# Decoder layer on one core: batch 0's norms, router, top-k rounds and score products put in another order

**Profile.** How to read it: one execution, slowest core, us unless ns; L and a number is a source line. 1 busy time by engine, 2 the same in 40 slices (tenths; PEclk the granted TensorE clock), 3 DMA queues, 4 the chain that set the end, 5 groups by cost and what they waited for, 6 DMA issues and landing times.

```text
span 241.0 us, 4069 instructions
## 1 busy us (share of the span) xinstructions
PE 219.3 (91%) x1373; PEld 159.2 (66%) x1382; DVE 186.5 (77%) x568; ACT 120.5 (50%) x213; POOL 94.7 (39%) x99
## 2 busy tenths in 40 slices
PE   7999997879987798899899999998998999999991
PEld 2554674735554365677665777776566999889980
DVE  5199689999978939999989679999986778572123
ACT  2444356789886926014877356369554220213100
POOL 8400028649041904422461254359552065121621
PEclk9999999999999979999999999999999999999997
DMA  4799100000000012300001023000000600006001
GB/s 139 249 356 287 50 8 16 23 0 3 0 3 0 7 31 61 150 0 3 1 16 31 3 85 157 3 0 1 3 0 2 220 22 4 0 2 241 3 0 44
DMA packets 12207, 13.39 MB, mean 56 GB/s; under 512 B 2445, under 2 KB 11418, under 8 KB 11674
## 3 DMA queue, kind: packets, MB, share of 16 engines
q1 hardware_dynamic: 12186, 13.13, 17.3%
HBM read 11.18 MB, written 1.09 MB: 51 GB/s over the span
## 4 chain that ended last, share of the span: by engine, by line
PE 44%; DVE 5%; ACT 4%; issue 3%; POOLq 0%; POOL 0%; ACTq 0%; DVEq 0%
PE MU L1320 10%; PE MG L1320 9%; PE MU L1333 4%; PE MG L1333 4%; PE AV L1277 3%; PE SA L1333 3%; PE ST L1262 3%; ACT wgu_expo_silu L637 2%; PE AV L1302 2%; PE AV L1157 2%; PE SA L1243 2%; DVE negm L899 1%; PE SA L1157 1%; PE AV L1353 1%; DVE work L824 0%
## 5 line engine op out<-in xcount | busy, mean ns | idle before, releaser
L637 ACT ACTIVATE wgu_expo_silu<-ST,cexp 128x512 f32<-128x512 f32 x64 | 40.5, 687 | 13.5 <-PE ST L1262 13.5
L472 POOL TENSOR_TENSOR wd_hid<-hid,cb 128x512 f32<-128x512 f32 x20 | 25.4, 1288 | 46.2 <-DMA cb<-comb_dram 25.0
L899 DVE TENSOR_REDUCE negm<-SA 128x2 f32<-128x512 f32 x64 | 41.1, 685 | 1.3 <-remote 1.1
L665 ACT ACTIVATE wgu_expo_silu<-MG 128x512 f32<-128x512 f32 x20 | 12.0, 598 | 45.7 <-PE MG L1320 45.7
L419 POOL TENSOR_TENSOR qs<-qs,qm 128x512 f32<-128x512 f32 x11 | 14.0, 1277 | 47.4 <-DVE qm L870 44.4
L449 POOL TENSOR_TENSOR rstd<-vare,halfneg 128x2 f32<-128x2 f32 (+1 forms) x16 | 10.8, 677 | 45.2 <-DVE vare L924 45.2
L1262 PE MATMUL ST<-qx,kmask 128*128 128x256 bf16 x128 | 23.4, 275 | 5.2 <-ACT wgu_expo_silu L637 3.1
L819 DVE MAX8 top<-work 128x8 f32<-128x256 f32 x72 | 26.8, 414 | 0.0
L977 DVE TENSOR_TENSOR hid<-MU,wgu_expo_silu 128x512 f32<-128x512 f32 x20 | 13.8, 690 | 15.6 <-PE MU L1320 13.4
L824 DVE MATCH_REPLACE8 work<-top,work 128x256 f32<-128x256 f32 x64 | 25.7, 410 | 0.0
L1243 PE MATMUL SA<-kmask,qx 128*128 128x512 bf16 x56 | 20.0, 381 | 3.2 <-DVE negm L899 2.6
(11 more groups left out here) (215 smaller groups left out, 483.2 us busy)
## 6 DMA issues: line engine op xcount, KB each, us to landing
cb<-comb_dram SPq DMA_DIRECT2D x4, 1152.0 KB, 5.8
x_sb<-in_x_dram SPq DMA_DIRECT2D x2, 512.0 KB, 4.9
wgu_expo_silu<-in_L_ffn_w_gate_dram SPq DMA_DIRECT2D x1, 1024.0 KB, 8.8
wgu_expo_silu<-in_L_ffn_w_up_dram SPq DMA_DIRECT2D x1, 1024.0 KB, 8.0
wd_hid<-in_L_ffn_w_down_dram SPq DMA_DIRECT2D x2, 512.0 KB, 5.9
out_dram<-yo SPq DMA_DIRECT2D x8, 128.0 KB, 1.7
wqkv_avT_attn<-in_L_attn_W_qkv_dram SPq DMA_DIRECT2D x1, 512.0 KB, 5.0
kmask<-k SPq DMA_DIRECT2D x32, 16.0 KB, 1.8
```

The costliest lines, as they stand in the source:

```text
L472: pool.tensor_tensor(hid[:, 2 * f:2 * f + 2, :], hid1[:, n % RING, :, :], weight, ALU.mult).then_inc(hid_done, 1)
L637: release(act.activation(expo[:, h % ER, :, :], src[:, :].rearrange("p (t s) -> p t s", t=QT), ACT.Exp, scale=cexp[:, 0:1]), ("st", b, h))
L899: release(dve.tensor_reduce(negm[:, t, h:h + 2], src[:, :].rearrange("p (h s) -> p h s", h=2), AX.X, ALU.max, negate=True), ("s", b, i))
```

**Starting point.**

| | before |
|---|---|
| median of 3 runs (lowest to highest) | 240.2 us (240.05 to 242.86) |
| profiled execution: time, span | 242.81 us, 241.0 us |
| busy share TensorE / VectorE / ScalarE / GpSimd | 91 / 77 / 50 / 39% |
| 80 to 84 us: busy TensorE, VectorE, ScalarE, GpSimd | 2.44, 4.00, 4.00, 3.84 us |
| 84 to 88 us: busy TensorE, VectorE; granted clock | 4.00, 2.08 us; 0.62 |
| 96 to 100 us: busy TensorE, VectorE | 2.93, 4.00 us |
| second norm of one tile (L962, 8 times): least, median, most | 403, 408, 1424 ns |

**Reference program.**

```python
# attention, 16 heads of 16 channels; q, k and v rounded to fp8 with one scale each
qkv = jnp.einsum('bsh,hf->bsf', x, W_qkv)
q8, q_scale = act_quant(q)                    # max|q| / 448, cast to float8_e4m3fn
scores = jnp.einsum('bhqd,bhkd->bhqk', q8, k8) * (q_scale * k_scale) / jnp.sqrt(hd)
out = jnp.einsum('bhqk,bhkd->bhqd', softmax(scores), v8) * v_scale
x = layernorm(x + out @ W_out + b_out)
# learned adjacency from the context: the largest 76 of 256 per row are kept
sim = jnp.einsum('bhnd,bhmd->bnm', Q, K) / (jnp.sqrt(d) * H)
threshold = jax.lax.top_k(sim, 76)[0][:, :, -1:]
A = jax.nn.sigmoid(sim) * (sim >= threshold)
x = layernorm(x + (1 - gamma) * x + gamma * (A + A.swapaxes(-1, -2)) * 0.5)
# 8 experts, 2 per token, and a shared one
ew, ei = jax.lax.top_k(x @ gate_w.T, 2)       # softmax of the two
h = jax.nn.silu(einsum('td,ehd->teh', x, w_gate)) * einsum('td,ehd->teh', x, w_up)
routed = combine(softmax(ew), ei, einsum('teh,edh->ted', h, w_down))
shared = silu(x @ sh_gate.T) * (x @ sh_up.T) @ sh_down.T
x = layernorm(x + routed + sigmoid(x @ se_gate_w.T) * shared)
```

**Modification.** Four groups of instructions of batch 0's stage are put elsewhere. On VectorE the second norms stand before batch 2's rounders; of batch 1's top-k rounds, the second and third stand between the router's scores and its weights, the fourth after the weights, the fifth behind expert pair 0's product. On ScalarE the copy of the transposed tokens stands before exponentials 10 and 11, and the router's tanh behind exponential 12 (the thirteenth); the maxima are copied one exponential earlier. On TensorE the filling products are spread over all key scores to the twelfth, two more stand between the tokens' transposes and the router's product, the router's product stands ahead of key scores 12 and 13, and both 14 and 15 stand between expert pair 0's gate product and the attention product.

```diff
--- before.py
+++ after.py
@@ -731,19 +731,19 @@
                 if b == 0:
                     exponentials(1, 0, 2)
                     attention_across(0)
-                    exponentials(1, 2, 5)
+                    exponentials(1, 2, 4)
                     maxima_out(1, 1)
-                    exponentials(1, 5, 8)
+                    exponentials(1, 4, 8)
                     tanh_sim(1)
                     scale_qkv(2, 2)
                     exponentials(1, 8, 10)
                     weigh_sim(1)
+                    tokens_out(0)
                     exponentials(1, 10, 12)
                     attended(1, 0)
-                    tokens_out(0)
-                    exponentials(1, 12, 15)
+                    exponentials(1, 12, 13)
                     router_tanh(0)
-                    exponentials(1, 15, NH)
+                    exponentials(1, 13, NH)
                     silus(0, 0)
                     weights_of_tokens(0)
                     attended(1, 1)
@@ -1090,9 +1090,9 @@
                     residual1(0)
                     adjacency_sum(0)
                     residual2(0)
+                    norm2(0)
                     rounders_of_queries_and_keys(2)
-                    norm2(0)
-                    topk_rounds(1, 0, 2)
+                    topk_rounds(1, 0, 1)
                 else:
                     if nxt:
                         heads_out(b)
@@ -1116,13 +1116,15 @@
                 if before:
                     experts_out(b - 1, 0)
                 found = router_scores(b)
+                if b == 0:
+                    topk_rounds(1, 1, 3)
                 router_weights(b, found)
                 if before:
                     experts_out(b - 1, 1)
                 if second:
                     rounders(b + 2, 2)
                 if b == 0:
-                    topk_rounds(1, 2, cuts[2])
+                    topk_rounds(1, 3, 4)
                 if nxt and not second:
                     heads_out(b + 1)
 
@@ -1132,6 +1134,8 @@
                         if f == 2 or f == 4:
                             split_maxima(b + 2, f // 4)
                     hidden(b, f)
+                    if b == 0 and f == 0:
+                        topk_rounds(1, 4, cuts[2])
                     if second:
                         row_maxima(b + 2, cuts_s[2 * f + 1], cuts_s[2 * f + 2])
                     elif nxt and f == 0:
@@ -1446,23 +1450,25 @@
                 scores_kept_busy(0, 2)
                 attention_across(0)
                 query_scores(1, NSF - 1, NSF)
-                scores_kept_busy(2, 3)
+                scores_kept_busy(2, 4)
                 project(0)
-                scores_kept_busy(3, 5)
+                scores_kept_busy(4, 5)
+                maxima_across(1, 1)
                 adjacency_transposes(0)
+                scores_kept_busy(5, 6)
                 attend(1, 0)
-                maxima_across(1, 1)
-                scores_kept_busy(5, 8)
+                scores_kept_busy(6, 10)
                 attend(1, 1)
-                scores_kept_busy(8, 12)
+                scores_kept_busy(10, 12)
                 tokens_across(0)
+                keep_running(2, "MU")
+                route(0)
                 key_scores(1, 12)
-                route(0)
                 key_scores(1, 13)
                 experts_in(0, 0, "g", wgT, wghigh, wglow)
                 key_scores(1, 14)
+                key_scores(1, 15)
                 attend(1, 2)
-                key_scores(1, 15)
                 route_across(0)
                 experts_in(0, 0, "u", wuT, wuhigh, wulow)
                 attend(1, 3)
```

**Predicted.** VectorE and TensorE were taken to share the limit, passing over at 109.16 us. The terms 1.1 + 2.9 - 1.0 - 0.6 gave 2.4 us net; from a 240.2 us base, 237.9 us was expected, range 236.3 to 240.3 us.

**Outcome.** The edit hardly moved the run time (-0.46%).

| | before | after |
|---|---|---|
| median of 20 runs (lowest to highest) | 241.79 us (240.05 to 243.13) | 240.85 us (239.66 to 241.45) |
| ratio after to before | | 0.9954, 95% interval 0.9933 to 0.9976 |
| profiled execution: time, span | 242.81 us, 241.0 us | 240.49 us, 238.7 us |
| profiled execution: mean granted clock | 0.988 | 0.997 |

The account below looks back on a forecast made before the run.

Parts of the forecast that it names:

- VectorE paces TensorE until the chain passes over near 109 us, and what is gained before reaches the end: Batch 0's stage: VectorE paces TensorE from about 94 to 109.16 us, so earlier VectorE gains reach the end if TensorE follows.
- The norms in front take about 0.8 us for 2.77 us, and VectorE reaches top-k 1.1 us earlier: Batch 0's second norms, ahead of the rounders: end near 79.6 us instead of 82.1 us; VectorE reaches top-k 1.1 us earlier.
- Two top-k rounds in the tanh's idle time save up to 2.9 us: Router: VectorE idled 3.44 us for the tanh; two rounds of 1.45 us moved there save up to 2.9 us.
- A new wait of about 1 us for the router's product: Router: a cost of about 1 us, since tokens still cross only after scores 10 and 11.
- Small router operations beside GpSimd's quantizing cost 0.6 us: Router on VectorE: a cost of perhaps 0.6 us beside GpSimd's quantizing, which now ends near 86 us.
- TensorE follows, and some of its later waits for VectorE close: TensorE's pair that took 3.57 us needs about 1.9 us, at least 1.6 us earlier; some later VectorE waits close the rest.
- TensorE no longer falls to its low clock: Two filling products and a shorter wait avoid the low clock; the slower case, TensorE idle twice at low clock, ends at 241.5 us.
- The base: Starting time for the forecast: 240.2 us for the kernel before, a median of three runs.

**Why the prediction was wrong.**

The change made the kernel 0.46% faster, 241.79 to 240.85 us, where 240.2 to 237.9 us was forecast. The main cause is this: **most of what I forecast from the trace before was the price of TensorE's low clock in that one execution, and not of the order.** The traced execution before (242.81 us) ran from 86 to 88 us at a granted clock of 0.50, that is 1.2 GHz of the two levels, after TensorE had been busy for only 2.44 of the 4 us before 84 us; expert pair 0's gate product then took 3.57 us for 1.89 us. With six filling products at the two idle places of the old order, of the kernel before, and nothing moved, all ten executions ran at 0.997 or more, none was left above 241.3 us, and the stage from the attention's transposes to batch 2's maxima took 40.33 us in place of 42.03 us. The whole change has 40.29 and 39.88 us in two traces. So 1.7 us of the stage was the clock's, and at equal clock the new order is worth 0.0 to 0.5 us in the stage, and 0.35 us in the medians (240.20 to 239.85 us, the latter of six executions). In lower-clock executions it gives 1.7 us (242.70 to 240.97 us); the 0.9 us of the result mixes the two.

Why the order gives so little at equal clock can be added up. In the filled old order the router's weights begin 20.54 us into the stage, behind two rounds of top-k; in the changed kernel they begin at 20.50 us, behind three. VectorE reached top-k 1.3 us earlier and no longer idled 1.75 us for the tanh, together 3.0 us; stretched router operations took 1.55 us of it, and the third round used the 1.45 us that were left. So the change stands one round ahead at that place, and part of it went again behind it, where VectorE waited for batch 2's moved queries, 0.78 us in one trace and 0.46 us in the other.

The Trainium skill, "TensorE: Matmul & The Clock Gate", section "What's actually happening", has only two clock states, half rate and full. The trace agrees: 0.50 in one stretch and 1.00 around it.

Point by point:

- *VectorE paces TensorE until the chain passes over near 109 us, and what is gained before reaches the end.* Right. The chain passes over in the same place, at 106.92 us, and the traced span fell by 2.3 us: 1.74 us in the stage, and 0.5 us from an earlier opening of that execution (its first tokens were transposed at 8.70 us and not at 9.21 us), which is luck and not the change.
- *The norms in front take about 0.8 us for 2.77 us, and VectorE reaches top-k 1.1 us earlier.* The sizes were right, 0.73 us, and top-k 1.3 us earlier in the stage; the worth was not. With the norms put in front and nothing else changed, the stage took 40.34 us, as long as the old order at the higher clock, and the times were within 0.15 us of before at either clock. There ScalarE still copied the transposed tokens 15.71 us into the stage, as in the filled old order, so VectorE waited 1.19 us for the router's product, 0.98 us for the tanh, and a router operation of 0.23 us took 1.01 us.
- *Two top-k rounds in the tanh's idle time save up to 2.9 us.* This is the step of the sum that failed. Of the 3.44 us of idle time half belonged to the low clock; in the filled old order it was 1.75 us, and more than that could not be saved. One of the two rounds, moreover, came from just ahead of the router, so only one more stood before the weights than in the old order. And the tanh, moved ahead, ended at 83.4 us, while VectorE was at the router's index work until 84.5 us: there was no idle time left for the rounds to fill. They only delayed the weights, and TensorE waited 2.65 us. With the weights put ahead of the rounds that wait fell to 0.85 us and no time was won, since TensorE then stood 3.41 us at the moves.
- *A new wait of about 1 us for the router's product.* It did not come: VectorE began on that product at 81.77 us with no idle time before it. ScalarE's copy of the tokens, now ahead of exponentials 10 and 11, started 13.11 us into the stage and not 15.71 us.
- *Small router operations beside GpSimd's quantizing cost 0.6 us.* They cost 1.55 us: 1.11 us for 0.23 us and 0.84 us for 0.17 us. The Trainium skill, "SBUF — State Buffer", section "Who interferes with whom", says that VectorE and GpSimd share one pair of ports, held for a whole instruction, and that a vector operation with two SBUF inputs also contends. The trace agrees: the stretched operations, one of them with two SBUF inputs, stand beside GpSimd's 1.3 us ones, and the norms shrank from 2.77 to 0.73 us once GpSimd had none in flight.
- *TensorE follows, and some of its later waits for VectorE close.* This missed a dependency. Batch 2's score products need its keys and queries, which go from the rounders through GpSimd and twelve moves issued one after another by SyncE. With the rounders behind the norms the first key move is issued 16.24 us into the stage and not 14.64 us (83.10 - 66.86, 82.00 - 67.36), and TensorE stood 1.59 us, then VectorE 0.78 us. With two of the twelve moves issued early, the wait was 0.68 us, the stage 39.25 us for 40.29 and 39.88 us, and the higher-clock executions took 238.97 us in the median for 239.85 us. So late moves took back 0.6 to 1.0 us.
- *TensorE no longer falls to its low clock.* Only in a part of the executions: 24 of 30 of the changed kernel were at 0.990 to 0.993 and took 1.1 us longer than the rest. With the 2.65 us wait filled it was 3 of 10; with the two early moves and that wait left as it was, 5 of 10. So the wait for the moves is a rival to the wait for the weights, and which of them lowers the clock is not shown: both traces of the changed kernel fell on executions without it.
- *The base.* I took the idle times from an execution of 242.81 us and subtracted their sum from 240.2 us, a median of three in which two were of the quicker kind. That alone puts a stretch into the sum that the base does not hold.

That executions of the kernel before at a clock of 1.000 (241.16 us) take longer than those at 0.996 (240.20 us) fits the opening of the kernel: a trace at 1.000 (with the filling) first transposed tokens at 9.39 us, one at 0.996 (with the norms moved) at 8.25 us, with stages of 40.33 and 40.34 us. One trace of each shows it, of kernels near to the one before.

What stays open: where the changed kernel's low clock lies, and why three executions with the filled wait took 242.8 to 243.6 us.

**What to carry to other kernels.**

Before summing rows, set the profiled execution's time and clock beside the median: if the trace is of another clock than the median, idle times behind the slow stretch are partly the clock's, and a few filling products tell the two apart. Compare the stage and not the span, as the opening alone moved by up to 1.2 us from trace to trace (8.19 to 9.39 us). When an operation is put behind another, follow everything that hangs on it through the other engines to the next consumer, queues of small moves included; here the first key move went out 1.6 us later in the stage, and TensorE stood 1.59 us and VectorE, which paces the stage, 0.78 us. And an idle stretch is worth filling only if it is still there once the rest of the change is in.

**What the runs showed of the hardware.**

- One kernel on one core had three kinds of executions by mean clock, 242.70, 240.20 and 241.16 us in the median, at 0.984 to 0.989, 0.996 to 0.997 and 1.000; with six filling products of 0.22 us at two idle places the slowest kind, 37 of 63 before, was 0 of 10.
- A higher mean clock is not a shorter time: nine opening products took 3.51 us in a trace at 0.996 and 4.02 us in one at 1.000, and the first token transposes stood at 8.25 and 9.39 us. What the mean clock of 0.996 held was low clock behind TensorE's last product.
- SyncE took 5.83 us to issue eight moves of 16 KB, about 0.73 us each, and the last of twelve landed about 1.9 us after it was issued (90.93 to 92.79 us). DMA was busy for 0.08 to 0.13 of the time from 84 to 90 us, so the issue and not the bytes set when the queries were there.
- Two router operations on 2 and 4 elements per partition took 1.11 us and 0.84 us beside GpSimd, where they take 0.23 us and 0.17 us without it.
